# Adjacency product with residual and layernorm: one TensorE loop over 31 chunks with branches, the fold in the next group's first chunk, the first x and u ahead of the matrix

## The edit

TensorE's nested loops over groups and chunks become one loop over 31 chunks. The first two products of each strip open the sums (start=True) and the last two close them (stop=True), each picked by a branch on the chunk's number in its group; the products with zeros go. The fold of a group is done in the next group's first chunk, after its third quarter, and the first quarter there waits for ScalarE's copy of the sums. `spread_step(1)` is now made in the chunk that uses it, after its first quarter. VectorE's parts of the group's end come later by a chunk or a few turns. SyncE issues the first two pieces of x and u ahead of the matrix.

```diff
@@ SyncE and ScalarE
+            load_x(sp, 0)
+            load_x(sp, 1)
             for g in range(G):
...
         def _(act):
-            load_x(act, 0)
-            load_x(act, 1)
+            act.sem_inc(sums_copied, Q)
...
             def copy_sums(g):
-                act.wait_ge(group_closed, g + 1)
+                act.wait_ge(quarter_used, (g + 1) * C * Q)
...
             stage(0)
-            stage(1)
             copy_spread(0)
-            copy_spread(1)
             for g in range(G):
                 for c in range(C):
-                    for s in range(STEPS):
-                        if g * C + c < LC:
-                            stage((g * C + c + 1) * STEPS + s)
-                            copy_spread((g * C + c + 1) * STEPS + s)
+                    for s in (1, 2):
+                        if g * C + c < LC or s == 1:
+                            stage((g * C + c) * STEPS + s)
+                            copy_spread((g * C + c) * STEPS + s)
@@ VectorE
                         if g > 0 and c == 1:
-                            row_stats(g - 1, 0)
-                            row_stats(g - 1, 1)
-                    turn(n, q, i)
-                    if turn_no == 5 and g > 0 and c == 0:
-                        dve.wait_ge(h_loaded, g * 16)
-                        add_residual(g - 1, 0)
-                        add_residual(g - 1, 1)
+                            dve.wait_ge(h_loaded, g * 16)
+                            for b in range(HALVES):
+                                add_residual(g - 1, b)
+                        if g > 0 and c == 2:
+                            for b in range(HALVES):
+                                aggregate_stats(g - 1, b)
+                            for b in range(HALVES):
+                                add_eps(g - 1, b)
                     if turn_no == 6 and g > 0 and c == 1:
                         for b in range(HALVES):
-                            aggregate_stats(g - 1, b)
-                        for b in range(HALVES):
-                            add_eps(g - 1, b)
+                            row_stats(g - 1, b)
+                    turn(n, q, i)
@@ TensorE
-            with pe.Fori(0, G - 1) as g:
-                zero_products(True, False)
-                with pe.Fori(0, C) as c:
-                    chunk(g, c)
-                zero_products(False, True).then_inc(group_closed, 1)
-                pe.wait_ge(const_ready, 3)
-                pe.wait_ge(sums_copied, (g + 1) * Q)
-                pe.wait_ge(x_rep_ready[1], ((g + 1) * C + 1) * 2)
-                fold_group(0)
-                fold_group(1)
-            zero_products(True, False)
-            with pe.Fori(0, C - 1) as c:
-                chunk(G - 1, c)
+            with pe.Fori(0, LC) as n:
+                done = pe.snap((n + 1) * 2)
+                ahead = pe.snap((n + 2) * 2)
+                c = pe.snap(n % C)
+                pe.wait_ge(turned[0], done)
+                pe.wait_ge(x_rep_ready[0], done)
+                with pe.If(c == 0):
+
+                    pe.wait_ge(sums_copied, (n // C + 1) * Q)
+                    products(0, range(2), start=True)
+                with pe.Else():
+                    products(0, range(2))
+                products(0, range(2, BLOCKS)).then_inc(quarter_used, 1)
+                pe.wait_ge(x_next_ready[1], done)
+
+                pe.wait_ge(h_ready, ((n + C - 1) // C + 1) * HALVES)
+                spread_step(1)
+                pe.wait_ge(turned[1], done)
+                products(1, range(BLOCKS)).then_inc(quarter_used, 1)
+                pe.wait_ge(x_next_ready[0], ahead)
+                pe.wait_ge(x_rep_ready[1], done)
+                spread_step(0)
+                pe.wait_ge(turned[2], done)
+                products(2, range(BLOCKS)).then_inc(quarter_used, 1)
+                with pe.If(c == 0):
+                    with pe.If(n > 0):
+
+                        pe.wait_ge(const_ready, 3)
+                        pe.wait_ge(x_rep_ready[0], ahead)
+                        fold_group(0)
+                        fold_group(1)
+                pe.wait_ge(turned[3], done)
+                products(3, range(BLOCKS - 2))
+                with pe.If(c == C - 1):
+                    products(3, range(BLOCKS - 2, BLOCKS), stop=True).then_inc(quarter_used, 1)
+                with pe.Else():
+                    products(3, range(BLOCKS - 2, BLOCKS)).then_inc(quarter_used, 1)
```

More of the change, by code:

```diff
@@ L76, in build @@
         x_in = sb("x_in", [P, STAGES, PIECE])
-        zeros = sb("zeros", [P, D])
         x_next = sb("x_next", [P, STEPS, PIECE])
@@ L102, in build @@
         turned = [sem(f"turned{q}") for q in range(Q)]
-        group_closed = sem("group_closed")
         quarter_used = sem("quarter_used")
@@ L256, in row_stats @@
             def row_stats(g, b):
-                dve.wait_ge(h_ready, 2 * (g + 1) + b + 1)
+                dve.wait_ge(h_ready, HALVES * (g + 2) + b + 1)
                 for n in range(b * RH, (b + 1) * RH):
@@ L278, in chunk @@
                         if g > 0 and c == 1:
-                            row_stats(g - 1, 0)
-                            row_stats(g - 1, 1)
-                    turn(n, q, i)
-                    if turn_no == 5 and g > 0 and c == 0:
-                        dve.wait_ge(h_loaded, g * 16)
-                        add_residual(g - 1, 0)
-                        add_residual(g - 1, 1)
+                            dve.wait_ge(h_loaded, g * 16)
[6 more added lines that the diff above has]
+                                add_eps(g - 1, b)
                     if turn_no == 6 and g > 0 and c == 1:
                         for b in range(HALVES):
-                            aggregate_stats(g - 1, b)
-                        for b in range(HALVES):
-                            add_eps(g - 1, b)
-            dve.sem_inc(h_ready, HALVES)
+                            row_stats(g - 1, b)
+                    turn(n, q, i)
+            dve.sem_inc(h_ready, 2 * HALVES)
             drop(0)
@@ L330, in spread_step, with product @@
                 last.then_inc(spread_ready, 1)
-            def product(step, block, e, r, moving, stop):
+            def product(step, block, e, r, moving, start, stop):
                 half = block % 2
@@ L337, in product, with products @@
                 return nc.tensor.matmul(acc[r][half * D:(half + 1) * D, 0:COLS], x_rep[part, step, kq, col:col + D],
-                                        moving[part], start=False, stop=stop)
-            def zero_products(start, stop):
-                for half in range(2):
+                                        moving[part], start=start, stop=stop)
+            def products(q, blocks, start=False, stop=False):
+                for k in blocks:
                     for r in range(Q):
[L343 to L346, removed]
-                return last
[L349 to L374, removed]
+                        last = product(q // E, k, q % E, r, adj_t[:, q, k * COLS:(k + 1) * COLS], start, stop)
+                return last
             def contract_last(q):
@@ L382, in contract_last @@
                             last = product(STEPS - 1, (q - 2) * HB + k, e, r, adj_t[:, q, j * COLS:(j + 1) * COLS],
-                                           q == Q - 1 and j >= BLOCKS - 2)
+                                           False, q == Q - 1 and j >= BLOCKS - 2)
                 last.then_inc(quarter_used, 1)
@@ L394, in _ @@
             spread_step(0)
-            pe.wait_ge(x_rep_ready[0], 2)
-            pe.wait_ge(x_next_ready[1], 2)
-            spread_step(1)
-            with pe.Fori(0, G - 1) as g:
-                zero_products(True, False)
-                with pe.Fori(0, C) as c:
-                    chunk(g, c)
-                zero_products(False, True).then_inc(group_closed, 1)
-                pe.wait_ge(const_ready, 3)
-                pe.wait_ge(sums_copied, (g + 1) * Q)
-                pe.wait_ge(x_rep_ready[1], ((g + 1) * C + 1) * 2)
-                fold_group(0)
-                fold_group(1)
@@ L411, in _ @@
             pe.wait_ge(turned[0], CHUNKS * HALVES)
             pe.wait_ge(x_rep_ready[0], CHUNKS * 2)
-            contract(0)
+            products(0, range(BLOCKS)).then_inc(quarter_used, 1)
+            pe.wait_ge(x_next_ready[1], CHUNKS * 2)
+            spread_step(1)
             pe.wait_ge(turned[1], CHUNKS * HALVES)
-            contract(1)
+            products(1, range(BLOCKS)).then_inc(quarter_used, 1)
             pe.wait_ge(x_rep_ready[1], CHUNKS * 2)
@@ L418, in _ @@
             contract_last(3)
-            pe.wait_ge(sums_copied, (G - 1) * Q + 2)
+            pe.wait_ge(sums_copied, G * Q + 2)
             pe.wait_ge(sums_added, 2)
@@ L452, in _ @@
             nc.gpsimd.memset(neg_half[:, :], -0.5).then_inc(const_step, 1)
-            nc.gpsimd.memset(zeros[:, :], 0.0).then_inc(const_step, 1)
             for i in range(7):
-                pool.wait_ge(const_step, 4 + i)
```

(5 more changed lines are left out.)

## What the kernel has to compute

```python
# x [8192, 64], adj [8192, 8192], u [8192, 64], all float32
keep = (u >= 0.1).astype(x.dtype)
x_drop = x * keep / (1.0 - 0.1)
y = x + jnp.matmul(adj, x_drop)
m = jnp.mean(y, axis=-1, keepdims=True)
v = jnp.var(y, axis=-1, keepdims=True)
out = (y - m) / jnp.sqrt(v + 1e-5)
```

## The kernel as it stood

| what | value |
|---|---|
| median of three runs | 720.7 us (720.5 to 721.48) |
| profiled execution, its own time | 723.47 us |
| span of the profile | 721.5 us |
| PE busy | 592.3 us (82%) |
| DVE busy | 595.5 us (83%) |
| ACT busy | 175.0 us (24%) |
| transfers | 277.12 MB, mean 384 GB/s over the span |
| granted TensorE clock, mean | 0.947 of full speed |

### Profiler output for the unedited kernel

One profiled execution on the slowest core, in us unless ns is written; L12 is line 12 of the kernel. 1 busy time (PEld: TensorE's weight loads), 2 busy tenths in 40 slices (PEclk: granted clock), 3 DMA queues, 4 the chain that ended last, 5 costly groups with the idle time before them and its releaser, 6 DMA issues.

```text
span 721.5 us, 36101 instructions
## 1 busy us (share of the span) xinstructions
PE 592.3 (82%) x17264; PEld 432.0 (60%) x17264; DVE 595.5 (83%) x430; ACT 175.0 (24%) x351; POOL 51.9 (7%) x74
## 2 busy tenths in 40 slices
PE   0128988888798898899798898899978898987995
PEld 0005766666566666676576666666656666664674
DVE  0068998889888898889888898889887898877994
ACT  0121222222212222322212222312222222212220
POOL 3020000002000110002000110002000020000201
PEclk9999999999998999999998999999988999988998
DMA  8949999999999899999999999999999799996880
GB/s 335 405 161 375 392 417 417 414 396 416 423 421 422 329 417 422 421 423 423 421 421 421 377 418 422 422 421 395 424 423 422 325 419 422 424 419 268 324 324 17
DMA packets 40454, 277.12 MB, mean 384 GB/s; under 512 B 1584, under 2 KB 3888, under 8 KB 8688
## 3 DMA queue, kind: packets, MB, share of 16 engines
q1 hardware_dynamic: 36016, 268.57, 90.5%
q0 software_dynamic: 2160, 7.08, 2.7%
q10 hardware_dynamic: 2256, 1.18, 0.6%
HBM read 274.73 MB, written 2.10 MB: 384 GB/s over the span
## 4 chain that ended last, share of the span: by engine, by line
PE 45%; DMA 25%; DVE 17%; issue 9%; ACT 3%; ACTq 0%; DVEq 0%; POOLq 0%; POOL 0%
PE acc L337 37%; DMA adj_in<-adj 19%; DVE adj_t L239 15%; DMA x_drop<-u 6%; PE spread L329 4%; PE spread L389 3%; ACT x_rep L190 2%; ACT x_in L201 1%; DVE stats L259 1%; PE acc L344 1%; DVE x_drop L225 0%; DVEq L236 0%; POOLq L64 0%; POOL rstd L432 0%; ACTq L141 0%
## 5 line engine op out<-in xcount | busy, mean ns | idle before, releaser
L239 DVE STREAM_TRANSPOSE adj_t<-adj_in 128x2048 f32<-128x2048 f32 x252 | 561.4, 2283 | 71.9 <-PE acc L337 42.7
L337 PE MATMUL acc<-adj_t,x_rep 32*64 32x256 f32 x16384 | 490.0, 391 | 58.9 <-DVE adj_t L239 50.7
L337 PEld LDWEIGHTS acc<-adj_t,x_rep 32*64 32x64 f32 x16384 | 385.9, 137 | 182.2 <-DVE adj_t L239 75.7
L190 ACT ACTIVATE x_rep<-spread 128x512 f32<-128x512 f32 x256 | 132.2, 602 | 484.1 <-PE spread L329 484.1
L329 PE MATMUL spread<-x_next,sel 32*128 32x512 f32 x512 | 75.8, 663 | 43.7 <-ACT x_next L182 32.5
L329 PEld LDWEIGHTS spread<-x_next,sel 32*128 32x128 f32 x512 | 20.6, 188 | 69.5 <-issue 56.7
L432 POOL TENSOR_TENSOR rstd<-var_eps,neg_half 128x4 f32<-128x4 f32 x16 | 16.3, 1027 | 578.0 <-DVE var_eps L269 578.0
L182 ACT ACTIVATE x_next<-x_drop 128x512 f32<-128x512 f32 x64 | 42.0, 657 | 11.2 <-DVE x_drop L225 11.2
L225 DVE SCALAR_TENSOR_TENSOR x_drop<-x_drop,x_in 128x512 f32<-128x512 f32 x8 | 5.1, 675 | 41.7 <-DMA x_drop<-u 41.7
L389 PE MATMUL spread<-fold,x_in 128*128 128x64 f32 x128 | 22.7, 351 | 20.2 <-ACT x_in L201 19.3
L389 PEld LDWEIGHTS spread<-fold,x_in 128*128 128x128 f32 x128 | 21.4, 261 | 23.8 <-issue 22.4
(11 more groups left out here) (19 smaller groups left out, 22.9 us busy)
## 6 DMA issues: line engine op xcount, KB each, us to landing
adj_in<-adj SPq DMA_DIRECT2D x62, 4096.0 KB, 16.5
adj_in<-adj SPq DMA_DIRECT2D x4, 2048.0 KB, 11.5
h<-x POOLq DMA_DIRECT2D x8, 256.0 KB, 6.7
out<-h POOLq DMA_DIRECT2D x7, 256.0 KB, 6.8
x_in<-x POOLq DMA_DIRECT2D x6, 256.0 KB, 5.6
x_drop<-u POOLq DMA_DIRECT2D x6, 256.0 KB, 6.7
x_in<-x ACTq DMA_DIRECT2D x2, 256.0 KB, 28.3
x_drop<-u ACTq DMA_DIRECT2D x2, 256.0 KB, 34.2
```

The source lines that it names most:

```text
L190: last = nc.scalar.activation(x_rep[:, s % STEPS, q, :], spread[q][:, :], COPY)
L239: nc.vector.transpose(dst[:, i], src[:, q // E, q % E]).then_inc(turned[q], 1)
L337: return nc.tensor.matmul(acc[r][half * D:(half + 1) * D, 0:COLS], x_rep[part, step, kq, col:col + D], moving[part], start=False, stop=stop)
```

## Expected

Transfers at about 421 GB/s were taken to bound most of the span, TensorE nearly as full. 720.7 - 12 (start) - 18 (group's end) + 2 (branches) = 693 us, put at 690 us for the clock, range 679 to 706.

## On the chip

Run time went down by 3.2%.

The changed kernel took 697.03 us (695.22 to 698.52) against 720.6 us (716.08 to 721.48) for the kernel before, measured together: a ratio of 0.968, interval 0.964 to 0.973, so 23.6 us less. In two later comparisons the kernel before had medians of 716.44 and 716.11 us, over runs from 712.29 to 721.93 us. The changed kernel ran in the first of the two and took 696.58 us there, so its gain in that one is 19.9 us (ratio 0.971, 0.965 to 0.976). The two profiled spans differ by 25.5 us, since the profiled execution of before, at 723.47 us, was one of its longer ones.

The account below looks back on a forecast made before the run.

Parts of the forecast that it names:

- the term for the start: Kernel's start: x and u first in the matrix queue land within about 8 us, removing the transfer hole; 12 us off.
- The largest term of the sum: Ends of groups: TensorE, gaining 30 us over seven groups, wins back 18 of 25 us lost by the transfers.
- the first half of chunk 0: Kernel's start: the first half of chunk 0 of the matrix should land at about 18 us.
- The zero products: Ends of groups: two sets of 1.09 us go, with the x_rep wait about 4.3 us a group.
- The 364 GB/s from 610 to 690 us: Late span: transfers below 421 GB/s lose 10.8 us, counted among losses that TensorE's gain at group ends should mostly recover.
- The branches: TensorE's loop: new modulo, division and branches cost perhaps 0.5 us a chunk, mostly hidden; 2 us on the path.
- The fear: TensorE's 31 chunks: each of four branches breaks the instruction stream, over 1.5 us each; about 750 us, slower 0.08.
- The clock: TensorE: being busier, it should keep its clock, so the likeliest time is 690 us instead of the sum's 693.

## Review

### Why the prediction was right, and where it missed

The forecast was 690 us, range 679 to 706, faster. The kernel took 697 us, 23.6 us less than before (19.9 us less in a second comparison, in which the kernel before ran faster). The direction was right, and so was the term for the start, in size and in mechanism. The largest term of the sum, the group's end, was taken at more than twice its size. Part of what it did bring had a cause that the prediction did not see: a second copy of TensorE's code. Without that luck the time would have lain higher in the range, by 4 to 7 us.

**The main cause is the start.** In the kernel before, the first x and u were issued by ScalarE beside the 4 MB matrix transfers, and the second u piece took 39.96 us to land; VectorE could not transpose before it, the ring filled, and the transfers fell to 161 GB/s from 40 to 60 us. With them first in SyncE's queue they were there at 8.1 us, and that window ran at 410 GB/s. The prediction took 12 us for this. With the move undone alone the kernel took 710.1 us, 13.5 us more than the changed one; with it added to a kernel that had TensorE's single loop but the old group's end, the time went from 712.2 to 701.7 us, 10.5 us less. So the term was right. What the runs do not separate is whether it matters more that the small loads go ahead or that they share SyncE's queue: the change does both. One detail was off: the first half of chunk 0 was expected at 18 us and its first transpose began at 22.8; the transfers did not pause for it (386 GB/s from 20 to 40 us and 410 from 40 to 60).

**The failed step is the gain of TensorE at the group's end.** The prediction took 18 us of it, less 2 us for branches, by saying that 4.3 us a group less on TensorE would win back most of the 25 us in which the transfers ran under 421 GB/s. TensorE's whole part, without the start, took the kernel from 716.4 to 710.1 us, 6.4 us. Three things were misread:

- The zero products were counted as path time, two sets of 1.09 us a group. The set that closes the sums took 0.69 us and ran while ScalarE was still copying x_rep, so it delayed nothing. Put back into the changed kernel, all sets were 10.7 us of busy time and cost 2.0 us, and the transfers of mid-span did not slow down (420 GB/s against 419). The transfers set the pace there: the change took them from 411 to 419 GB/s between 100 and 640 us, and the fullest slices of both pages mostly stand at 422. In that stretch TensorE's wait for ScalarE fell from 19.3 to 6.6 us, but its wait for transposes rose from 43.5 to 50.9 us. Over the whole span the products took 503.7 us instead of 490.0. So by these traces most of what was taken from TensorE came back as waiting and as slower products.
- The 364 GB/s from 610 to 690 us was put down to TensorE lagging behind the group's end. Much of it is the way the kernel ends: before the last slice, three slices of the page lose 12.9 us against 422 GB/s after the change, and lost 15.0 us before. The changed kernel's trace shows two parts of it. SyncE waited 11.3 us for VectorE's transposes before one of the last pieces, and the transfers ran at 88 GB/s from 650 to 655 us; and the last piece landed before 675 us. No run tested this.
- The part that did come back there had another cause. The kernel before held the chunk's code twice, once for seven groups and once for the last. In chunk 28, the first of the last group and the first pass through the second copy, TensorE stood 1.45, 1.19 and 2.49 us with nothing to release it. In the changed kernel with its loop merely written as two copies, four such gaps (5.6 us) appeared in chunk 28, the instruction queue made 13 fetches instead of 8, the five more all between 614 and 638 us, and the kernel took 703.7 us instead of 696.6. In the kernel before with only its loops made one, the gaps were gone and it took 712.2 us instead of 716.1. So having a single copy is worth 4 to 7 us, the larger figure where the kernel is already fast. The prediction had read the page and the ends of groups, and had not asked what "issue" was in front of TensorE's products in the last group.

**The branches.** They were priced at 0.5 us a chunk, mostly hidden, and feared at over 1.5 us each. The chain shows 0.41 us from a transpose to the first product of a chunk, against 0.04 us before the change, and 0.2 to 0.3 us of issue at a chunk's start when TensorE is not waiting: in five such places from 100 to 640 us they sum to 1.1 us. The fear was of the right kind, since a first pass through code does stop TensorE; but a branch to code that had run already did not.

**The clock.** The likeliest time was put 3 us lower, since a busier TensorE should keep its clock. The granted clock was 0.947 before and 0.945 after. TensorE is hardly busier where the transfers bound it, 481.4 of the 540 us from 100 to 640 us against 477.2, and its 4.27 us of waiting before chunk 28 was followed by a clock of 0.72 from 610 to 620 us. This step failed as well.

By medians the account is then: start 10.5 to 13.5 us, one copy of the code 4 to 7 us, and all the rest, 2 to 5 us. The rest is the zero products, the fold in its new place, the second spreading of x moved into its chunk, and VectorE's later turns. Without the early start it was worth 2.1 us (712.2 to 710.1 us), with it 5.1 us (701.7 to 696.6 us), each across two chips; the zero products are at most 2.0 us of it. The parts are not strictly additive, and how much the fold alone gives was not measured. The medians of the kernel before varied by some 4 us between comparisons, and the last and smallest terms lie near that.

Of the queues the trace of before shows this from 4.5 to 9 us (packets, MB, share): the matrix queue (q1) and the one with x and u (q10) moved the same number of packets, and a packet of the matrix is far larger, about 8.2 KB against 0.5 KB. At 205 packets in 4.5 us the 1 MB of the first x and u would take some 45 us by this estimate, and its last piece landed 42.4 us into the span.

```profile
q1 hardware_dynamic: 205, 1.68, 89.8%
...
q10 hardware_dynamic: 205, 0.10, 8.2%
```

The Trainium skill, "DMA: Bandwidth & Descriptors", section "Queues, rings and completion order", states that each DMA engine goes round its queues packet by packet; by that rule two queues with work get equal numbers, and the trace agrees, 205 and 205.

Of the code, the runs show that a second copy added 5 fetches and 0.08 MB, 16 KB each. In the changed kernel 8 fetches served the whole program with its 31 passes through the loop, and none of them lies between 80 and 665 us, although the 5 added ones say that the loop's body spans about five blocks. The Trainium skill, "Runtime: NRT & Kernel Launch", section "Instruction fetch mechanics", states that instructions come in blocks of 16 KiB, which agrees. It also states that a taken branch to a block outside the current window of two stops the engine for a fetch. That does not hold for TensorE here: a later pass fetched nothing. The same section gives TensorE an instruction memory of 128 KiB, and a body of about five blocks, some 80 KB by the fetches, would stay in that.

### What to carry to other kernels

Where small loads stand in front of everything, issue them first in the queue that carries the large ones, not beside them. Before counting shortened work on an engine as gain, see what that engine waits for next to it: if it is data, most of the gain can become waiting. On an engine with a long unrolled body, one loop with branches beats two copies of the body, and gaps put down to "issue" in a late, peeled part are a sign of the price.

### What the runs showed of the hardware

The first pass through a second copy of the chunk's code cost TensorE 5.1 to 5.6 us of gaps, with fetches of 16 KB beside them; no later pass shows such a gap or a fetch. In chunk 0 of the changed kernel gaps of the same kind stand, 0.86 and 2.81 us. Two queues shared the DMA engines by packets, and 1 MB in small packets took 42 us beside 4 MB transfers of large ones, and 8 us ahead of them. In the changed kernel TensorE waited 2.3 to 4.3 us before the first quarter of 16 chunks, and in all but one of them that quarter then took 5.2 to 6.6 us instead of 3.6 to 3.7. In the case of 4.3 us the granted clock was 0.50, the lower level (1.2 GHz), from 612 to 614 us.
